# Self-attention on eight cores: early values in four quadrants, bf16 sink terms, idle banks for the first projections, two sequences finished together

## The edit

- The early product is made by `weigh_early` in four 64x64 quadrants, with the early probabilities of 64 keys each: two quadrants read `v` itself, two a copy of it in the upper 64 partitions, without zeros. It is written behind the transposed probabilities, in the last 128 columns of the two `a_pt` banks, and issued between the scores and the transposes. `pt_copy` moves transposed tile and early output together, 512 columns for 384.
- `a_po` holds the late output alone, 256 columns for 512. GpSimd rounds and splits the early output from the copy (`early_split`).
- The tiles of scores are laid out anew: the mask is written by eight instructions of 128 columns for four of 256, and the sinks by four bf16 instructions with `ones` and three terms (`sink_terms`) for four float32 ones with the identity.
- The output bias is added with the copy of `yT`, and not by GpSimd.
- The norms of both sequences of a block go through one pass (`BlockNorm`), in six stages; before, each sequence had eight and GpSimd two more for the keys.
- The first projections of keys, queries and values each use a bank of their own; the weights of queries and outputs are split piece by piece in the first 16 steps, where before the query weights were split ahead of the first step.

```diff
+class BlockNorm:
...
+    def dve_moments(self, dve, blk, n, src, width):
+        done = blk * self.per + n + 1
+        for k in range(self.seqs):
+            ins = dve.bn_stats(self.stats[:, n, k, :], cols(src, k, width))
+        ins.then_inc(self.stats_done, 1)
+        dve.wait_ge(self.stats_done, done)
+        for k in range(self.seqs):
+            ins = dve.bn_aggr(self.mv[:, n, k, :], self.stats[:, n, k, :])
+        ins.then_inc(self.moments, 1)
...
+    def pool_rstd(self, pool, blk, n):
+        done = blk * self.per + n + 1
+        every = lambda tile: tile[:, :].rearrange("p (a k) -> p a k", a=1).broadcast_to([128, self.seqs, 1])
+        pool.wait_ge(self.moments, done)
+        pool.tensor_tensor(self.var_eps[:, n, :, :], self.mv[:, n, :, 1:2], every(self.g.eps), ALU.add).then_inc(self.eps_added, 1)
+        pool.wait_ge(self.eps_added, done)
+        pool.tensor_tensor(self.rstd[:, n, :, :], self.var_eps[:, n, :, :], every(self.g.minus_half), ALU.pow).then_inc(self.rstd_ready, 1)
...
-    R_W = L_W + E_W + 1
+    R_W = L_W + HS
     Q0 = 4 * L_W
+    LATE, EARLY, LATE_SINK, EARLY_SINK, SINK = (0, R_W + E_W), (L_W, R_W), (0, R_W + HS), (S, R_W), (S, R_W + HS)
     P_UNIT, T_HALF = Q0 + 4 * E_W, 6 * HS
-    EARLY, SINK = (L_W + 1, L_W), (L_W, L_W + HS)
     with ExitStack() as ctx:
...
-        mask = sb("mask", [128, 4 * HS], BF16)
+        ln_g, ln_b = sb("ln_g", [128, DM]), sb("ln_b", [128, DM])
+        mask = sb("mask", [128, 2 * HS], BF16)
+        ones = sb("ones", [128, HS], BF16)
...
+        FINISH = {6: [1], 7: [2], 8: [3], 9: [4], 11: [5], 13: [6]}
...
+        first_banks = {("k", 0, 0): p_s[:, 0, :], ("k", 0, 1): p_s[:, 1, :], ("q", 0, 0): p_s[:, 2, :], ("q", 0, 1): p_t[:, 0, :],
+                       ("v", 0, 0): p_t[:, 1, :], ("v", 0, 1): p_o[:, :]}
         def book_all():
-            uses = [("x", 0), ("k", 0, 0), ("k", 0, 1), ("v", 0, 0), ("v", 0, 1), ("q", 0, 0), ("q", 0, 1), ("q", 1, 0)]
+            uses = [("x", 0), ("k", 0, 0), ("k", 0, 1), ("q", 0, 0), ("q", 0, 1), ("v", 0, 0), ("v", 0, 1), ("q", 1, 0)]
             for u in range(N + STEPS):
...
+            return oT[part][:, pair % 2, :, sq * S + HS:(sq + 1) * S]
+        def early_tile(part, u):
+            pair, sq = divmod(u, 2)
+            return oT[part][:, pair % 2, :, sq * S:sq * S + HS].rearrange("p (a g) s -> p g a s", g=2)
+        def early_raw(u):
+            return probsT[:, (u + V_LAG) % 2, :, T_HALF:BANK].rearrange("p g (a s) -> p g a s", a=2)
...
+        split_parts = [(wk, piece(0), wk_raw, wk_loaded, 16), wq_piece(0), (wv, piece(0), wv_raw, wv_loaded, 16), wq_piece(1)]
+        split_at, wq_split, wo_split = {}, [1, 3], []
+        for u in range(STEPS):
+            if u % 2 == 0 and u // 2 + 2 < NP:
+                split_at[u] = len(split_parts)
+                wq_split.append(len(split_parts))
+                split_parts.append(wq_piece(u // 2 + 2))
+            if u % 2:
+                split_at[u] = len(split_parts)
+                wo_split.append(len(split_parts))
+                split_parts.append((wo, piece(u // 2), wo_raw[u // 2], w_wo, 6 * 16))
...
-                    need(sp, oT_done, 2 * (4 * (n - 1)))
-                    of_head = lambda r: v[0:HS, blk % 2, :].rearrange("p (b g d) -> p b g d", b=PER, d=HD)[:, :, 2 * pair + r]
-                    for r in (0, 1):
-                        for sq in (0, 1):
-                            k, at = slot(sq, r), (sq * 2 + r) * HD
-                            sp.dma_start(early_v[k * HS:(k + 1) * HS, n % 2, at:at + HD], of_head(r)[:, sq]).then_inc(early_loaded[n % 2], 16)
+                    need(sp, late_done, 4 * (n - 1))
+                    of_heads = v[0:HS, blk % 2, :].rearrange("p (b g n) -> p b g n", b=PER, n=2 * HD)[:, :, pair]
+                    sp.dma_start(early_v[HS:S, n % 2, :].rearrange("p (b n) -> p b n", b=PER), of_heads).then_inc(early_loaded[n % 2], 16)
...
+                def early_split(u):
+                    for k in (0, 1):
+                        pool.wait_ge(pt_copied[k], u + 2)
+                    need(pool, y_done, u // 2 - 1)
+                    pool.tensor_copy(early_tile(0, u), early_raw(u)).then_inc(early_rounded, 1)
+                    pool.wait_ge(early_rounded, u + 1)
+                    pool.tensor_tensor(early_tile(1, u), early_raw(u), early_tile(0, u).bitcast(F32), ALU.subtract).then_inc(early_ready, 1)
...
+                def late_round(u):
+                    act.wait_ge(late_done, u + 1)
+                    need(act, y_done, u // 2 - 1)
+                    act.activation(late_tile(0, u), p_o[:, 0:2 * S].rearrange("p (c s) -> p c s", c=4), ACT.Copy).then_inc(late_rounded, 1)
+                def pt_copy(u):
+                    at = pt_width(u)
+                    act.wait_ge(pt_made[1], pt_count(u))
+                    need(act, late_done, min(u - 3, N))
+                    need(act, early_ready, u - 4)
+                    act.activation(probsT[:, u % 2, 1, at], p_t[:, 1, at], ACT.Copy).then_inc(pt_copied[1], 1)
...
+                def late_rest(u):
+                    dve.wait_ge(late_rounded, u + 1)
+                    dve.tensor_tensor(late_tile(1, u), p_o[:, 0:2 * S].rearrange("p (c s) -> p c s", c=4), late_tile(0, u).bitcast(F32), ALU.subtract).then_inc(late_ready, 1)
...
+                def finish(blk, stage):
                     if stage == 0:
                         what = ("y", blk)
                         wait_made(dve, what)
-                        need(dve, res2_ready, blk)
                         dve.tensor_tensor(res[:, :], p_w[:, 0:PER * DM], x_block(blk), ALU.add).then_inc(work_free, 1)
                     if stage == 1:
-                        dve.wait_ge(res2_ready, blk + 1)
-                        norm.dve_moments(dve, b, 0, sum2)
+                        wait_freed(dve, ("y", blk))
+                        norm.dve_moments(dve, blk, 0, res, DM)
+                        if blk == 0:
+                            dve.wait_ge(g.context_loaded, 16)
+                        norm.dve_moments(dve, blk, 1, cols(g.context, blk, PER * DC), DC)
                     if stage == 2:
-                        if b == 0:
-                            dve.wait_ge(g.context_loaded, 16)
-                        norm.dve_moments(dve, b, 1, cols(g.context, b, DC))
+                        norm.dve_scale(dve, blk, 0, x_block(blk), res, DM).then_inc(x1_ready, 1)
                     if stage == 3:
-                        norm.dve_scale(dve, b, 0, x_of(b), sum2).then_inc(x1_ready, 1)
+                        dve.wait_ge(x1_ready, blk + 1)
+                        norm.dve_moments(dve, blk, 2, x_block(blk), DM)
+                        need(dve, con_g_ready, blk)
+                        norm.dve_scale(dve, blk, 1, con, cols(g.context, blk, PER * DC), DC).then_inc(con_ready, 1)
                     if stage == 4:
-                        dve.wait_ge(x1_ready, b + 1)
-                        norm.dve_moments(dve, b, 2, x_of(b))
+                        need(dve, n1g_ready, blk)
+                        norm.dve_scale(dve, blk, 2, n1, x_block(blk), DM).then_inc(n1_ready, 1)
                     if stage == 5:
-                        need(dve, con_g_ready, b)
-                        norm.dve_scale(dve, b, 1, con[:, :], cols(g.context, b, DC)).then_inc(con_ready, 1)
+                        dve.wait_ge(xc_ready, blk + 1)
+                        norm.dve_moments(dve, blk, 3, xc, DM)
                     if stage == 6:
-                        need(dve, n1g_ready, b)
-                        norm.dve_scale(dve, b, 2, n1[:, :], x_of(b)).then_inc(n1_ready, 1)
-                    if stage == 7:
...
+                    for pr in (0, 1):
+                        first, step = (HS, E_W) if pr == 0 else (R_W, L_W)
+                        for r in (0, 1):
+                            rows = slice(r * HD, (r + 1) * HD)
+                            for a in (0, 1):
+                                masked = tiles[r][a * HS:(a + 1) * HS, first:first + 2 * step].rearrange("p (h k) -> p h k", h=2)[:, :, 0:HS]
+                                pe.matmul(masked, g.ident_bf[rows, rows], mask[rows, :].rearrange("p (h k) -> p h k", h=2),
+                                          start=pr == 0, stop=False, skip_group_check=True)
                     for r in (0, 1):
-                        rows, k = slice(r * HD, (r + 1) * HD), slot(u, r)
+                        rows = slice(r * HD, (r + 1) * HD)
                         for a in (0, 1):
-                            masked = tiles[r][a * HS:(a + 1) * HS, :, 1 + HS:1 + HS + 2 * (EARLY[k] - 1 - HS)].rearrange("p g (h k) -> p g h k", h=2)[:, :, :, 0:HS]
-                            pe.matmul(masked, g.ident_bf[rows, rows], mask[rows, :].rearrange("p (g h k) -> p g h k", g=2, h=2),
-                                      start=True, stop=False, skip_group_check=True)
-                    for r in (0, 1):
```

(144 more changed lines are left out.)

282 lines of the change are left out of this document (127 added, 155 removed).

## What the kernel has to compute

```python
# x: (B, S=128, 128); H = 64 heads of 64, HK = 8 key/value heads, sinks: one logit per head
q = (x @ Wq.T + bq).reshape(B, S, H, HD).transpose(0, 2, 1, 3)
k = (x @ Wk.T + bk).reshape(B, S, HK, HD).transpose(0, 2, 1, 3)   # repeated 8 times
v = (x @ Wv.T + bv).reshape(B, S, HK, HD).transpose(0, 2, 1, 3)   # repeated 8 times
scores = einsum('bhqd,bhkd->bhqk', q, k) * scale                  # causal: qi >= kj
logits = concatenate([scores, sink], axis=-1)
probs = softmax(logits, axis=-1)[..., :-1]
o = einsum('bhqk,bhkd->bhqd', probs, v).transpose(0, 2, 1, 3).reshape(B, S, H * HD)
x = layernorm(x + (o @ Wo.T + bo))
# then the first norm of the next sublayer, and its normed keys
```

## The kernel as it stood

| measure | value |
|---|---|
| time, median of 3 runs | 1750.92 us (1748.11 to 1890.58) |
| the profiled execution: time, span | 1751.7 us, 1749.9 us |
| TensorE (PE) busy in the span | 1534.2 us (88%) |
| VectorE (DVE), ScalarE (ACT), GpSimd (POOL) busy | 1160.7, 1142.7, 721.2 us |
| from 400 to 700 us: PE, DVE, ACT, POOL busy | 291.32, 238.80, 239.14, 150.95 us |
| from 400 to 700 us: granted TensorE clock | 1.00 |
| from 0 to 70 us: TensorE's longest wait, for the load of the sinks | 11.6 us |

### Its profile

The page is one execution under the profiler, slowest core; times in us unless marked ns, Lnnn a source line. Parts: engine busy times, 40 slices in busy tenths (PEclk is TensorE's granted clock), DMA queues, the critical chain, the costliest instruction groups (busy, mean ns, idle before and its releaser), DMA issues. The chain is left out here.

```text
span 1749.9 us, 57619 instructions; the slowest of 8 cores (1733.7 to 1749.9 us)
## 1 busy us (share of the span) xinstructions
PE 1534.2 (88%) x22196; PEld 1207.8 (69%) x22196; DVE 1160.7 (66%) x2600; ACT 1142.7 (65%) x5227; POOL 721.2 (41%) x1111
## 2 busy tenths in 40 slices
PE   4899999999999999999999999999188398898694
PEld 3677777777777787777777777777156265687372
DVE  3668787787877778787787877877344243334455
ACT  2787877878787787877877878788055043332362
POOL 1235454554545445454554545545422122241130
PEclk9999999999999999999999999999599677798897
DMA  6000000000000000000000000000301600000000
GB/s 169 4 7 6 10 7 9 10 6 9 7 9 9 7 9 6 10 9 7 9 6 10 9 6 10 6 7 5 84 1 51 207 1 1 0 1 1 1 2 6
DMA packets 42928, 32.01 MB, mean 18 GB/s; under 512 B 25824, under 2 KB 38176, under 8 KB 42144
## 3 DMA queue, kind: packets, MB, share of 16 engines
q1 hardware_dynamic: 42656, 28.32, 6.1%
HBM read 23.84 MB, written 0.26 MB: 14 GB/s over the span
## 5 line engine op out<-in xcount | busy, mean ns | idle before, releaser
L489 ACT ACTIVATE room<-a_s,a_shift 128x129 f32<-128x129 f32 (+1 forms) x2048 | 676.1, 357 | 63.2 <-DVE a_shift L579 27.9
L445 POOL TENSOR_TENSOR room<-room,a_rden 128x516 f32<-128x516 f32 (+1 forms) x512 | 416.0, 833 | 591.4 <-DVE a_rden L585 591.4
L489 ACT ACTIVATION_READ_ACCUMULATOR room<-a_s,a_shift 128x1 f32 x2048 | 453.5, 221 | 0.0
L578 DVE TENSOR_REDUCE a_shift<-a_s 128x4 f32<-128x516 f32 x256 | 178.0, 695 | 102.4 <-PE a_s L768 98.6
L503 ACT ACTIVATE room<-a_pt 128x384 f32<-128x384 f32 x256 | 125.7, 491 | 180.9 <-PE a_pt L783 180.7
L550 DVE TENSOR_TENSOR a_qT<-a_work,a_bq 128x512 f32<-128x512 f32 x256 | 175.1, 684 | 99.9 <-PE a_work L701 99.6
L768 PE MATMUL a_s<-a_kT,a_qT 64*64 64x128 f32 (+1 forms) x8192 | 224.0, 248 | 0.0
L768 PEld LDWEIGHTS a_s<-a_kT,a_qT 64*64 64x64 f32 x8192 | 195.5, 135 | 0.0
L594 DVE TENSOR_TENSOR a_oT_l<-a_po,a_oT_h 128x512 fp32r<-128x512 f32 x256 | 176.1, 688 | 11.3 <-ACT a_oT_h L498 11.3
L701 PE MATMUL a_work<-a_xT_h,a_wq_h 128*128 128x256 f32 x512 | 171.6, 335 | 4.6 <-DVE a_wq_l L536 2.0
L798 PE MATMUL a_po<-room,a_v 128*64 128x256 f32 x1024 | 167.5, 405 | 1.0 <-DVE a_oT_l L594 1.0
(11 more groups left out here) (409 smaller groups left out, 2940.4 us busy)
## 6 DMA issues: line engine op xcount, KB each, us to landing
a_early_v<-a_v SPq DMA_DIRECT2D x256, 16.0 KB, 1.8
a_x<-x SPq DMA_DIRECT2D x16, 128.0 KB, 2.5
w_f_w<-L_ffn_w1T SPq DMA_DIRECT2D x1, 2048.0 KB, 10.3
w_f_w<-L_ffn_w3T SPq DMA_DIRECT2D x1, 2048.0 KB, 16.1
w_g_keys<-L_attn_keys SPq DMA_DIRECT2D x1, 2048.0 KB, 10.1
nx_all<-L_attn_WqT SPq DMA_DIRECT2D x1, 1536.0 KB, 11.6
room<-L_xattn_a_li_w SPq DMA_DIRECT2D x5, 256.0 KB, 6.3
nx_all<-L_attn_WqT SPq DMA_DIRECT2D x1, 512.0 KB, 7.5
```

What stands on the lines that cost most here:

```text
L445: ins = pool.tensor_tensor(tiles, tiles, rden[:, u % 2, seg:seg + 4].rearrange("p (h a) -> p h a", a=1).broadcast_to([128, 4, width]), ALU ...
L489: ins = act.activation(probs[:, u % P_RING, to:to + width], s[:, pr * R_W + first:pr * R_W + first + width], ACT.Exp, bias=shift[:, par, s ...
L578: dve.tensor_reduce(late, tiles[:, :, :, 0:L_W], X_AXIS, ALU.max, negate=True).then_inc(shift_ready, 1)
```

## On the chip

Faster: a run takes 4.0% less time than it did.

The changed kernel takes 1681.91 us (median of 4 runs) against 1751.14 us for the kernel before, a ratio of 0.9602 with a 95% interval from 0.9571 to 0.9633: 69.2 us less. Now and then an execution of any of these kernels is some per cent slower than the others; the ratios and their intervals leave such executions out, the medians don't.

What follows compares the result with a forecast made beforehand. TensorE was taken to bound the self-attention, busy 291 of 300 us. 64 us from the steps, 6 at the start and 6 at the end, less 15 for stalls, made 61 us saved: 1690 us, range 1668 to 1730.

Steps and rivals of the forecast that it cites:

- The term for TensorE: Self-attention step: mainly the early product leaves TensorE's line, 0.25 us a step, 64 us over 256 steps.
- The quadrants: Early product in four quadrants, priced by the scores' 32 quadrant instructions in 0.80 us: about 0.27 us, today 0.53 us.
- The sinks: Sink terms in bf16 on TensorE's line: save perhaps 0.04 us a step.
- The other engines keep up: Self-attention: GpSimd's two passes, near 0.62 us each, fit its idle time; ScalarE gains a little, its copy starts 0.27 us later.
- the ring: Self-attention: waits through scores, transposes, longer copy and exponentials, with GpSimd's passes holding VectorE up; could outgrow today's step by 0.1 us.
- the way to a slower kernel: Self-attention: the wait ring becomes longer than today's step by 0.1 us, and the kernel takes 1775 us.
- What was given back: Self-attention: 15 us taken back for stalls, as both engines give up slack and joint finishing steps put long blocks on VectorE.
- blocks of VectorE work of over 2 us: Finishing steps of two sequences at once put these blocks on VectorE; 15 us taken back for the stalls.
- Start and end: Start: no wait for all small loads, idle banks, about 6 us; end: last two sequences finished together, about 6 us.
- the waits for loads: Kernel start: TensorE no longer waits for all small loads and works in idle banks, together about 6 us.

## Afterwards

### Why the prediction was right

The forecast was 1690 us, in a range of 1668 to 1730 us, and 1681.91 us was measured, 69.2 us less than the 1751.14 us before.

**The main cause.** TensorE's line sets the step of the self-attention, and the change took 0.27 us out of it: from the mask to the query projection a plain step takes 2.28 us where it took 2.55, and the step fell from 4.16 to 3.90 us, 256 times. Of the 0.27 us the early product gave 0.21 (it holds TensorE for 0.32 us in four 64x64 quadrants without zeros, and held it for 0.53 us), mask and sinks 0.06. Where that came from is shown by runs with one thing changed. With the early product over 128 rows against zeros again, same place, same copies, the step was 4.28 us and the kernel took 1764.12 us, 82.2 us more. With the quadrants kept but issued behind the transposes it took 1714.91 us in a comparison in which the kernel before took 1743.06 us, a ratio of 0.9838 against 0.9602, some 41 us more; the loop of 256 steps grew by 39.4 us. With float32 sinks it took 1697.56 us, 15.6 us more. These parts don't add up, since they overlap: the full product is dearer between scores and transposes than between transposes and late product (a loop of 1223.8 against 1211.9 us), and the quadrants are cheaper there (1144.4 against 1183.9 us). Each form was cheaper beside a group of its own tile shape: the kernel before and the changed one change the shape four times a step, and the kernels with the full product behind the scores or with the quadrants behind the transposes five times. The gain is that of the pair, quadrants and place.

**The term for TensorE, forecast 0.25 us a step, measured 0.26.** The total was right, its parts less so. The quadrants were priced by the scores, 32 like instructions in 0.80 us, at 0.27 us in place of 0.53, a saving of 0.26 us; they hold 0.32 us and save 0.21. The sinks were forecast at 0.04 us and gave 0.06, with the mask. The forecast's parts made 0.30 us, of which it took 0.25 without saying why the rest was left off, and 0.27 came: so close a hit of the sum is in part luck. What the forecast left out is the change of tile shape. The scores' 0.80 us held 0.10 us of it: with a 64*64 group next, the following group starts after 0.70 us. The late product lost the same 0.10 us again, with 0.58 us to a 128*128 group where it had 0.48 us to the early product of its own shape, so the two cancel. That the term held rests on the place, which the forecast did not price: behind the transposes the same quadrants hold 0.38 us and the scores 0.80, and the plain step is 4.06 to 4.11 us. The same gap shows in the run with the full product between scores and transposes: by lengths of work alone I expected 51 us more of it, and it took 82. The step itself was misread: the forecast has it at 4.4 to 4.6 us, while a plain step took 4.16 us and the mean of the steady blocks was 4.63; no term of the sum rests on that.

**The other engines keep up, forecast and found.** GpSimd took the two passes of the early output, 0.40 and 0.73 us where the forecast had 0.62 each, out of idle time: what it idles ahead of the division fell from 138.4 to 80.0 us in 300 us. ScalarE kept its idle time ahead of the copy of the transposed tile, 59.5 us in 300 where it had 49.0. The copy starts 0.17 us later in a step (1.84 us behind the start of the mask, and 1.67 before), where the forecast had 0.27. But the reserve of the ring, which the forecast named as the way to a slower kernel, is nearly used up. In a plain step of the changed kernel the first half of the exponentials ends 0.17 us before the next scores (0.45 us in the kernel before):

```profile
526.35 0.22 ACT L511 ACTIVATION_READ_ACCUMULATOR room<-a_s,a_shift 128x1 f32 x1
...
526.74 0.31 PE L799 MATMUL a_s<-a_mask,ident_bf 64*64 64x128 bf16 x8
```

With the full product behind the transposes, which lets the copy start 2.26 us into the step, ScalarE did end last, the step was 4.20 to 4.29 us where TensorE's line needs about 4.11, and that kernel ran at 1.0007 of the time before. There, and with the quadrants behind the transposes, most plain steps end 0.14 us behind the exponentials, as soon as these allow; measured by that, the changed kernel with its 0.17 us has 0.03 us left. The forecast's time for this way to a slower kernel, 1775 us, was 0.1 us a step on top of the time before, without the 12 us that it took off for start and end; with them it would have been about 1765.

**What was given back, forecast 15 us, measured about 14.** Had each of the 256 steps become shorter by 0.26 us, the loop would have lost 66.6 us; it lost 52.8. The forecast named blocks of VectorE work of over 2 us, made by finishing two sequences at once, as the reason. That is shown for a part of it, with blocks of 1.2 and 1.5 us: steps 6 and 8 of a block, which project keys and values through the one work bank, took 5.68 and 5.97 us where 5.28 and 5.72 had been, and with the stages moved off them they took 5.00 and 4.94. In step 8 of the changed kernel VectorE does the finishing from 427.79 us and only then, at 429.33 us, copies the queries out of the bank, and TensorE waits for the copy:

```profile
427.79 0.47 DVE L132 BATCH_NORM_STATS2 a_ln_stats<-a_x 128x6 f32<-128x128 f32 x2
...
429.33 0.68 DVE L592 TENSOR_TENSOR a_qT<-a_work,a_bq 128x512 f32<-128x512 f32 x1
...
430.06 0.50 PE L744 MATMUL a_work<-a_wv_h,a_xT_h 128*128 128x512 f32 x1 [1.10 <-DVE a_qT L592]
```

Against this, step 10, which projects values too and has no finishing stage any more, lost 0.67 us of stall, so that in the steady blocks the missed gain is only 0.54 us a block, some 8 us in all. Moving the stages did not bring it back: step 12 went from 4.75 to 5.64 us, the loop became 2.7 us shorter, and the kernel took 1682.34 us. The other 6 us are in the first block, 83.0 us where it was 81.2 and where 77.0 would have been the gain of 16 steps. Six pieces of the query weights are now split there; that they are the reason was not tried, and the size of this term, right to a microsecond, is luck.

**Start and end, forecast 6 and 6 us, measured 8.2 and 5.4.** With all first projections in one bank again the first scores came at 28.4 us; they come at 22.9 us in the changed kernel and came at 31.1 us before. So 5.5 us are the idle banks and 2.7 us the order of loads and splits, though the forecast named the waits for loads first; it did not divide its 6 us. The last block is finished in 12.9 us and not 18.3, up to the next sublayer.

About 3 us of the 69.2 I lay on nothing: the later sublayers, whose code is the same, differ by up to 17 us between the cores of one execution.

### What to carry to other kernels

Where TensorE is busy 97% of a stage, price a change from start to start of its groups, in a plain step, and see which tile shape stands before and behind, counting the changes of shape in a step before and after the edit: here a small group was cheapest beside groups of its own shape. Before calling off the other engines, follow the ring that goes back to TensorE and note how much it has left, for the next saving of the kind can be paid only up to that. A stall at a shared bank need not go when the work that causes it is moved; look at every position of the block, not at the ones that were bad.

### What was not expected of the hardware

- A change of tile shape between two groups showed as 0.10 us: the same scores reached to the next group in 0.70 us when it was 64*64, and in 0.80 us when it was 64*128 or 128*64. The late product, behind the transposes in both kernels, reached to the next group in 0.48 us when it was 128*64 like itself, and in 0.58 us when it was 128*128.
- An early product over 128 rows with zeros held 0.59 us between scores and transposes, 0.49 us between transposes and late product, and the same product in quadrants 0.32 and 0.38 us.
- Where the exponentials end the step, the next mask started 0.14 us behind them in seven of eight plain steps (both kernels with the early product behind the transposes), and 0.05 us behind them in the eighth (with the full product).
- GpSimd took 397 ns for a rounding copy of 256 columns and 729 ns for the subtraction of as many.
